# Graph layer in front of a mixture of experts: the order of gather quarters and sums on TensorE

### What does this kernel compute?

```python
xn = _layernorm(x)
# GNN: softmax over the incoming edges of each node, by segments
x_proj = (xn @ W).reshape(n, H, D)
e_exp = exp(alpha_src[row] + alpha_dst[col] - m[col])
out = segment_sum((e_exp / s[col])[:, :, None] * x_proj[row], col)
# MIX: second-order features of the normalized keys and queries
kv_mod = einsum('bhni,bhnj,bhne->bhije', kn, kn, vN)
kv = einsum('bhnd,bhne->bhde', kn, vN)
y = A * einsum('bhni,bhnj,bhije->bhne', qn, qn, kv_mod) + scale**2 * einsum('bhnd,bhde->bhne', qn, kv) + scale**4 * vsum
out = (y[..., 1:] / y[..., :1]) @ Wproj.T + bproj
# FFN
Hh = gelu(xf @ W1 + b1)
probs = softmax(Hh @ Wg + bg); assign = argmax(probs)
out = probs[assign] * (Hh @ Wd[assign] + bd[assign])
```

### What does the change do?

Four things. In the k loop TensorE runs `k_back(t)` ahead of tile t's quarters, instead of behind them. 20 sets, not 22, are taken in the k loop; the q loop still has 22 and the FFN has 10 instead of 8. In the q loop and in the FFN the quarters of a step are split by a new function, `around`: those up to the last end of a set come early in the step, the others late; the q loop's `c_turn` moves forward as well. And VectorE makes the three products with the probabilities' parts behind the order of the nodes instead of ahead of it.

```diff
--- before.py
+++ after.py
@@ -60,7 +60,7 @@
 CHUNKS = [(c * QT, min(QT, T - c * QT)) for c in range(-(-T // QT))]
 STEPS = 2 * QT
 PROJ = [(c, j, min(2, n - j)) for c, (t0, n) in enumerate(CHUNKS) for j in range(0, n, 2)]
-K_SETS, Q_SETS = 22, 44
+K_SETS, Q_SETS = 20, 42
 PAIRS = -(-T // 2)
 D_LEAD, D_LAST = 5, 14
 
@@ -79,6 +79,12 @@
 K_QUARTERS = quarters(0, K_SETS, [0] + [1] * (T - 1))
 Q_QUARTERS = quarters(K_SETS, Q_SETS, [n for _, n in CHUNKS for _ in range(STEPS)])
 D_QUARTERS = quarters(Q_SETS, SETS, [1] * (D_LEAD + D_LAST))
+
+
+def around(part):
+
+    last = [i + 1 for i, (_, q) in enumerate(part) if q == 3]
+    return (part[:last[-1]], part[last[-1]:]) if last else ([], part)
 
 
 def ended(part):
@@ -1210,10 +1216,6 @@
             for lo, hi in ((0, 9), (9, 17), (17, T)):
                 dve.tensor_tensor(is_lo[:, lo:hi, :], over(iota_bf[:, :], P, 0, [[0, hi - lo], [1, 128]]),
                                   over(slot_lo[:, lo:hi], P, 0, [[1, hi - lo], [0, 128]]), ALU.is_equal).then_inc(r_spread, 1)
-            for c in range(3):
-                ins = dve.tensor_tensor(spread[:, :, 2 + c, :], is_hi[:, :, :], over(prob_parts[:, c, :], P, 0, [[1, T], [0, ST]]), ALU.mult)
-            ins.then_inc(r_probs, 1)
-
             link(dve.tensor_tensor(r_h[:, :], r_s[:, :], ends, ALU.add))
             link(dve.tensor_tensor(ev32[:, :, :], over(part_at[:, :], 1, 0, [[1, ST * PARTS], [0, NE]]),
                                    over(r_h[:, :], 1, 0, [[0, ST * PARTS], [1, NE]]), ALU.is_ge))
@@ -1223,6 +1225,10 @@
             dve.wait_ge(r_ordered, 1)
             link(dve.tensor_scalar(order_f[:, :], B[4][:, 0:ST], float(P), float(P * T_BASE), ALU.mult, ALU.add))
             dve.tensor_tensor(order_i[:, :], B[4][:, ST:2 * ST], order_f[:, :], ALU.add).then_inc(routed, 1)
+            for c in range(3):
+                ins = dve.tensor_tensor(spread[:, :, 2 + c, :], is_hi[:, :, :], over(prob_parts[:, c, :], P, 0, [[1, T], [0, ST]]), ALU.mult)
+            ins.then_inc(r_probs, 1)
+
             dve.wait_ge(r_weighed, 1)
             link(dve.tensor_copy(order_p[:, :], B[1][:, 0:ST]))
             link(dve.tensor_tensor(order_p[:, :], B[1][:, ST:2 * ST], order_p[:, :], ALU.add))
@@ -1396,8 +1402,8 @@
                 q_turn(t, t % 2, 0)
                 if t + 2 < T:
                     k_front(t + 2, t % 2, 0)
+                k_back(t, t % 2, 0)
                 k_sets(t, 0, 0)
-                k_back(t, t % 2, 0)
 
             pe.wait_ge(sums_made, 1)
             for G in range(4):
@@ -1490,6 +1496,12 @@
                 for i in range(STEPS):
                     s = c * STEPS + i
                     q_sums(s, c, i // QT, i % QT)
+                    if (c, i) in C_IN_Q:
+                        c_turn(C_IN_Q[(c, i)], B[7], seven[0])
+                        seven[0] = (c_q, C_IN_Q[(c, i)] + 1)
+                    early, late = around(Q_QUARTERS[s])
+                    for u, part in early:
+                        g_part(u, u % 2, u // 2, part)
                     if s:
                         q_products(s - 1)
                     if i % QT == 0:
@@ -1500,10 +1512,7 @@
                         q_project(before[i - 2])
                     if i in (5, 6):
                         q_norm(c, i - 5)
-                    if (c, i) in C_IN_Q:
-                        c_turn(C_IN_Q[(c, i)], B[7], seven[0])
-                        seven[0] = (c_q, C_IN_Q[(c, i)] + 1)
-                    for u, part in Q_QUARTERS[s]:
+                    for u, part in late:
                         g_part(u, u % 2, u // 2, part)
             q_products(len(CHUNKS) * STEPS - 1)
             q_project(len(PROJ) - 1)
@@ -1553,20 +1562,22 @@
             d_hidden0, d_hidden1 = d_hidden(0), d_hidden(1)
             pe.wait_ge(q_mo, len(PROJ))
             for n in range(-D_LEAD, T):
-                parts = D_QUARTERS[n + D_LEAD] if n < D_LAST else []
+                early, late = around(D_QUARTERS[n + D_LEAD] if n < D_LAST else [])
                 if n in C_IN_D:
                     c_turn(C_IN_D[n], B[1], (c_q, C_IN_D[n]))
                 if 0 <= n + 4 < T:
                     d_turn(n + 4, n % 2, 0)
                 if 0 <= n + 3 < T:
                     d_hidden0(n + 3, (n + 3) % 2, 0)
+                for u, part in early:
+                    g_part(u, u % 2, u // 2, part)
                 if 0 <= n:
                     d_gate_sum(n, n % 2, 0)
                 if 0 <= n + 3 < T:
                     d_hidden1(n + 3, (n + 3) % 2, 0)
                 if 0 <= n + 1 < T:
                     d_gate(n + 1, (n + 1) % 2, 0)
-                for u, part in parts:
+                for u, part in late:
                     g_part(u, u % 2, u // 2, part)
                 if 0 <= n + 2 < T:
                     d_turn_hidden(n + 2, n % 2, 0)
```

### What does the profiler show before the change?

How to read it: one execution, slowest core, us unless ns; L and a number is a source line. 1 busy time by engine, 2 the same in 40 slices (tenths; PEclk the granted TensorE clock), 3 DMA queues, 4 the chain that set the end, 5 groups by cost and what they waited for, 6 DMA issues and landing times.

```text
span 929.8 us, 19886 instructions
## 1 busy us (share of the span) xinstructions
PE 802.4 (86%) x7527; PEld 502.1 (54%) x7528; DVE 543.0 (58%) x1047; ACT 354.1 (38%) x780; POOL 480.1 (52%) x511
## 2 busy tenths in 40 slices
PE   1996888987887699999999998999999926999995
PEld 0383554544454444454544446556555515888885
DVE  6699798778778425526446266655555473333332
ACT  1465655655565144434433331343435410111110
POOL 5004777777777677777766673544300002444442
PEclk9999999999998799999999997999999966999998
DMA  9136666666666996665555563778724603554520
GB/s 216 35 113 173 162 161 164 166 159 163 164 163 165 239 292 185 159 162 161 161 139 153 138 161 90 213 218 266 229 78 148 223 23 104 169 159 153 167 76 1
DMA packets 62415, 145.74 MB, mean 157 GB/s; under 512 B 12596, under 2 KB 34440, under 8 KB 62202
## 3 DMA queue, kind: packets, MB, share of 16 engines
q0 software_dynamic: 32768, 103.58, 40.3%
q1 hardware_dynamic: 29562, 40.99, 15.2%
HBM read 125.35 MB, written 25.14 MB: 162 GB/s over the span
## 4 chain that ended last, share of the span: by engine, by line
PE 63%; POOL 14%; DVE 10%; issue 8%; DMA 3%; ACT 2%; DVEq 0%; POOLq 0%; SPq 0%; ACTq 0%
POOL rows L540 13%; PE pairsum L1612 11%; PE pairsum L1528 9%; PE bank L1322 6%; PE pairsum L1430 5%; PE bank L1440 5%; PE bank L1476 3%; PE bank L1537 3%; PE bank L1600 2%; PE bank L1327 2%; PE bank L1546 2%; PE bank L1450 1%; PE bank L1460 1%; PE bank L1467 1%; DMA hs<-hidden,order_i 1%
## 5 line engine op out<-in xcount | busy, mean ns | idle before, releaser
L540 POOL DMA_INDIRECT rows<-table,src_sb x416 | 401.0, 964 | 251.8 <-issue 112.5
L1322 PE MATMUL bank<-onehot,rows 128*128 128x72 bf16 x1968 | 94.5, 201 | 35.0 <-DMA rows<-table,src_sb 17.5
L1612 PE MATMUL pairsum<-Wd_sb,hsT 128*128 x512 | 116.9, 382 | 0.1
L1322 PEld LDWEIGHTS bank<-onehot,rows 128*128 128x128 bf16 x1968 | 80.1, 102 | 65.5 <-issue 41.0
L959 DVE TENSOR_TENSOR kkx<-bank,kd 125x4096 f32<-125x4096 f32 x25 | 110.4, 4415 | 0.3 <-ACT kd L636 0.3
L1612 PEld LDWEIGHTS pairsum<-Wd_sb,hsT 128*128 128x128 f32 x512 | 95.8, 192 | 12.2 <-issue 0.5
L1528 PE MATMUL pairsum<-W_sb,dxs 128*125 128x512 f32 x200 | 96.2, 609 | 0.0
L551 POOL DMA_INDIRECT hs<-hidden,order_i x32 | 32.3, 1010 | 111.9 <-DVE order_i L1225 102.4
L699 ACT ACTIVATE Fb<-pairsum 128x1000 f32<-128x1000 f32 (+1 forms) x56 | 48.2, 912 | 84.9 <-PE pairsum L1430 84.9
L745 ACT ACTIVATE hsT<-bank 128x512 f32<-128x512 f32 x32 | 19.1, 597 | 143.0 <-PE bank L1600 143.0
L557 POOL DMA_INDIRECT out<-so,order_i x32 | 32.9, 1028 | 76.8 <-DVE so L1248 76.8
(11 more groups left out here) (277 smaller groups left out, 1347.1 us busy)
## 6 DMA issues: line engine op xcount, KB each, us to landing
hidden<-h SPq DMA_DIRECT2D x25, 448.0 KB
Wd_sb<-in_Wd SPq DMA_DIRECT2D x8, 1024.0 KB, 7.7
rows<-table,src_sb POOLq DMA_INDIRECT x416
table<-tb_all SPq DMA_DIRECT2D x12, 346.5 KB
x_all<-in_x SPq DMA_DIRECT2D x5, 560.0 KB
mixo<-in_x SPq DMA_DIRECT2D x5, 560.0 KB
hidden<-mixo SPq DMA_DIRECT2D x25, 112.0 KB
hidden<-h SPq DMA_DIRECT2D x25, 52.0 KB
```

The costliest lines, as they stand in the source:

```text
L540: pool.indirect_dma_start(out=rows[:, v // 4 % 2, m % SLOTS, :], out_offset=None, in_=table, in_offset=bass.IndirectOffsetOnAxis(ap=src_sb ...
L1322: pe.matmul(into[:, EP * c:EP * c + WIN], rows[:, b, j, low * C + 128 * c:low * C + 128 * c + 128], onehot[:, b, j, 0:WIN], start=(j == 0 ...
L1612: ins = pe.matmul(B[2 + b % 2][PART * j:PART * j + PART, 0:C], hsT[:, b % 2, k // 4, at_:at_ + PART], Wd_sb[:, k, ds(col[j], C)], start=(k ...
```

### How long did it take before?

| | |
|---|---|
| time, median of 3 | 930.23 us |
| profiled execution, its own time | 931.68 us |
| its span | 929.8 us |
| PE busy | 802.4 us (86%) |
| DVE busy | 543.0 us (58%) |
| ACT busy | 354.1 us (38%) |
| POOL busy | 480.1 us (52%) |
| chain that ended last | PE 63%, POOL 14%, DVE 10%, issue 8% |

### Faster or slower?

New time over old: 1.048, so slower.

The kernel after takes 975.24 us, the median of 4 runs (974.89 to 976.29), the kernel before on the same chip 930.96 us (928.89 to 932.22). The ratio is 1.048 (95% interval 1.0458 to 1.0502): 44.3 us slower.

A forecast was written before the change was run, and what follows sets the result against it. The prediction took the k loop to be bound by a chain between PE and DVE, with POOL's gathers waiting. Its sum was 930.2 + 32 - 7 + 4 - 2.3 = 957 us; it took 956, range 942 to 965.

The forecast's parts named there:

- The chain: K loop: product, sums, quarters, addition, next product in series, 10.9 to 11.0 us per set-ending period; loop ends 32 us later.
- splitting the quarters puts products between, which hides it; minus 7: Q loop: products between quarters hide PE's 10.1 us wait for DVE's addition; moved turns may wait a little; 7 us saved.
- two more sets in the FFN, plus 4: FFN: two more sets add 8 quarters of 0.64 us, less a few hidden waits; 4 us lost.
- the order ahead of the probabilities, minus 2.3: After the FFN: most of the 2.79 us products leave the way to the last gathers; 2.3 us saved.
- 905 us: K loop: rival that the loop follows the gathers, which need 20 us less with 20 sets; chance of faster 0.06.

### Why the direction was right and the size too small

The prediction said slower, 956 us, and 975.24 us were measured: the forecast loss of 26 us was 44.3 us. The range ended at 965 us, so the time lies outside.

**The main cause.** In the k loop TensorE now takes a tile's sums, which wait for VectorE's feature product, ahead of the gather quarters; VectorE adds the set that these quarters end ahead of its next feature product. In a tile in which a set ends each engine waits for the other, and product, sums, quarters, addition and next product become one chain. The periods show it: 7.6 us where no set ends, and 10.3, 10.8, 11.5 and 12.7 us on average where one, two, three and four quarters stand ahead of the addition; in the kernel before these were 7.6, 8.7, 9.7, 8.8 and 10.0 us. Two runs show the cause from both sides. The swap of the two, sums ahead of quarters, put alone into the kernel before took 973.44 us against 931.24, +42.2 us. With the addition moved behind the feature product and TensorE's changed order kept, the changed kernel took 914.65 us instead of 975.24. Undoing only the swap in the changed kernel gave 918.14 us.

**The chain was right, its sum a little short.** The prediction added up a period with a set's end from the product's 4.41 us, 2.3 for the sums, 0.64 for each quarter up to the set's last, 0.2 for the hand-over and 2.46 from the addition to the next product. With one to four quarters that makes 10.0, 10.7, 11.3 and 11.9 us, against the means of 10.3, 10.8, 11.5 and 12.7; without a set's end 7.6 us were forecast and 7.60 measured. It took 18 periods at 10.9 to 11.0 us, and they averaged 11.16. So the last feature product came at 332.9 us where 331 was forecast. Behind it the prediction put nothing on top, but the stretch up to the turned sums grew by 2.5 us, as PE waited for that product and then made the last sums at half clock, 4.2 us instead of 2.3. In all 36.1 us were lost up to the turned sums instead of 32: 4 us of the miss. PE's granted clock in this stretch was 0.90 against 0.95 before, and PE was busy 198 instead of 186 us there although it had 112 fewer one-hot products; at half clock four of the products that make queries and keys took 3.40 instead of 1.88 us in one period, so that the products behind them ended after the feature product, which delayed the sums there by some 0.3 us. How much of the 4 us is the clock's wasn't isolated.

**Wrong: "splitting the quarters puts products between, which hides it; minus 7".** This is the largest miss, 8.5 us: the q loop took 1.5 us more. The prediction looked at PE's side, where other products now stand between a set's last quarter and the next set's first. But on VectorE, too, the addition has its place in program order, behind other work of the same step. In three of the eight waits VectorE stood idle at a shift or weighing for a product that PE makes late in the step; in the five others it was busy with a reciprocal of 3.3 us ahead of the addition. An earlier quarter on PE brings neither forward. The wait for the addition was 10.1 us before, 12.3 us after, and again 10.1 us with the q loop's old order restored: that kernel, with the k loop's swap undone too, took 916.52 us, against 918.14 with the swap undone and the split kept. I had read who waits, and not what stands ahead of the releaser on its own engine.

**Mis-sized: two more sets in the FFN, plus 4.** The stage took 8.1 us more in the changed kernel, and 4.4 to 7.0 us more in the three other kernels with ten sets there (swap undone; addition moved; swap undone and the q loop's old order). PE's busy time rose by 7.1 us for 8 quarters of 0.64 us, 5.1 us; the granted clock was 0.96 against 0.97 (0.99 in the kernel with 4.4 us), which goes the way of the rest but wasn't isolated. The waits of quarters for the addition, which the split was to hide, grew instead, from 2.5 us in 3 times to 3.9 us in 5.

**Nearly right: the order ahead of the probabilities, minus 2.3.** The order came 2.8 us sooner, and 1.2 us were lost up to the first expert product, where the first fetch took 0.73 us longer to issue: minus 1.6.

The four misses, 4, 8.5, 4.1 and 0.7 us, all go the same way and make 17 of the 18 us between the prediction's sum of 957 and the 975.24 measured; none hid another.

**The way to the other side.** The prediction held 905 us possible if the loop kept following the gathers with 20 sets. With the swap undone it did: the products' stretch shrank from 217.2 to 197.2 us, the 20 us for 16 gathers, but the FFN's 7.0 and the q loop's 1.5 us came on top, the loop began 3.1 us later (85.2 against 82.1 us), and the whole took 918.14 us. The two parts don't add up: the swap put alone into the kernel before costs 42.2 us and the rest of the change gives 13.1, which would make +29.1, not +44.3. Under the chain the gathers no longer set the pace, so two sets fewer shorten that stretch by 4.1 us (254.9 with the swap alone, 250.8 with the whole change) instead of 20.

### What carries over to other kernels?

Before swapping two blocks on one in-order engine, write down for each what it waits for and who waits for it, and where that waiter stands in the other engine's program: work that filled a wait isn't free to move behind it when the other engine waits for that work ahead of its next long instruction. A consumer's instruction that only closes an account, like the addition here, belongs behind the instruction that feeds the partner. And a saving at one bottleneck is worth nothing while another chain sets the pace; price it again after every other part of the change.

### What did the runs show of the hardware?

The issue of an indirect DMA on POOL can be longer beside some VectorE instructions. In this kernel it takes 0.95 us for 128 table rows; beside the one-hot comparison (L901 after, L895 before), both of whose inputs lie in SBUF, it took for example 1.44 and 1.50 us (of the 35 issues that overlap a comparison after, 14 took over 1.0 us, at most 1.53), and the first fetch of hidden rows 1.74 us beside the probabilities' products against 1.01 us alone:

```profile
421.32 0.75 DVE L901 TENSOR_TENSOR onehot<-iota_bf,dloc 128x576 bf16<-128x576 bf16 x1
421.45 1.44 POOL L546 DMA_INDIRECT rows<-table,src_sb  x1 [0.30 <-issue]
```

Beside the 4.41 us feature product, which reads one input from a PSUM bank, 99 of 100 issues stay at 0.95 us; the one at 1.38 also overlaps L957, which has two SBUF inputs:

```profile
216.18 0.95 POOL L546 DMA_INDIRECT rows<-table,src_sb  x1 [0.30 <-issue]
...
217.43 0.95 POOL L546 DMA_INDIRECT rows<-table,src_sb  x1 [0.30 <-issue]
```

The Trainium skill, "SBUF — State Buffer", section "Who interferes with whom", says that a VectorE instruction with two SBUF inputs contends with a GpSimd instruction that reads SBUF, while one with at most one SBUF input, outside certain modes, doesn't. The trace agrees with both halves, by 1.44 us against 0.95 and 1.74 against 1.01, and by 0.95 us beside the feature product; that the port is the cause was not tested by a run.

PE's granted clock was lower where PE stood idle more: 0.95 over the k loop before, 0.90 after (PE busy 186 of 226 and 198 of 262 us), 0.98 with the addition moved (181 of 206 us). What set it was not tested by a run.
